# Graph 2's first three neighbour levels gathered in node order, its lists sorted by TensorE, and new orders of slots 0 to 3

## The chip, the cores and the metric

One core of one Trainium2 chip runs the whole program. The metric is the time of one execution on the device in microseconds, the median of several runs. The profiled execution is a single one of them. Engines carry the profile's names: PE is TensorE, DVE is VectorE, ACT is ScalarE, POOL is GpSimd, SP only issues DMAs.

## What is computed

Eight graphs of 1024 nodes with 128 channels, each with an adjacency matrix of about 1% ones. Two layers follow one another, each on a normalized input and added to what came before.

```python
h = jnp.maximum(_layernorm(x, axis=-1), 0.0)
x = x + _L0_gnn_ref(adj, h, W, b)       # pooled neighbours
h = jnp.maximum(_layernorm(x, axis=-1), 0.0)
x = x + _L1_gnn_ref(h, adj, ...)        # attention
```

The first layer takes for each node its first 25 neighbours by number, the maximum over their rows (and over 0 if there are no more than 25), and then `relu([h, maximum] @ W + b)`. The second is attention of 8 heads of 16 channels, allowed where there is an edge in either direction or on the diagonal, with an output projection, two normalizations and a feed-forward part of 512 channels.

## The kernel before, in words

The attention of graph `g` is slot `g`, 32 steps long: four units (a half of the queries by a half of the heads) of eight key tiles. In a step TensorE computes the scores of one key tile for four heads and adds the mask (`scores`, L1680 and L1684), ScalarE takes the exponentials (`exps`, L1479), and TensorE multiplies those of the step before by the values (`contexts`, L1700). Scores of a step wait for the exponentials of the step before, as there is one buffer of them in PSUM. Everything else is hung on steps by hand: tables such as `RANK_AT`, `NEAR_AT`, `MASK_AT`, `PROJ_AT` and `aggregate_steps` say at which step TensorE and ScalarE do a piece for the graph before (output projection at steps 4 and 5, feed-forward, sums turned at steps 14 and 17 by `turn_sum`, L1759), for the next graph `f` (its rows `hl` turned at steps 18 and 19, the pooled maxima `ag` turned at step 20, L1587, the linear layer at 21 and 22, projections from 26) or for the one after it. Both engines execute in order: a piece whose input is late holds up the attention.

VectorE follows an order written out as a list of calls per slot (`first_slot`, `second_slot`, `middle`). Its calls are `list_tile` and `merge_pair` (the 25 smallest neighbours of a tile of nodes, from an adjacency tile that SP loads), `find_crowded`, `crowded_tiles`, `make_lists` and `list_ranks` (rank of a node by its number of neighbours, with a count made by TensorE in between), `pool_tile` (maximum over the gathered rows of a tile, L1020), `low_levels` (the first part of that for tile 0), `linear`, `context`, `residual`, `add_input` (L1066) and `finish` (second normalization and the result), and `first_norm`.

Pooling: nodes are sorted by degree, so that a tile of 128 nodes needs only as many gathers as its largest degree (`BASE`, at most 25). GpSimd issues each gather as an indirect DMA (`gather_tile`, L693): one neighbour for each of 128 nodes. For a graph from `AHEAD` on, here 2, it first scatters the eight tiles of lists to DRAM in rank order (`scatter_lists`, L666), reads them back (`load_lists`, L659), gathers, and scatters the maxima back to node order (`send`, L673) into `pooled_rows`, from where SP loads `ag` (`load_pooled`, L523). Gathers are paced by the scores (`PACE`): each waits for a given step. Graphs 0 and 1, which come before there is enough to hide this behind, are done differently: their first five levels are gathered in node order before the ranks are known (`gather_first`, L715), TensorE sorts the lists by a product with a one-hot matrix that VectorE writes into `keys` (`list_ranks`, L920; `sort_lists`, L1712; `sorted_lists`), and `join_first` (L963) takes the maximum of the two parts. The buffer of gathered rows, `nb_low`, has two halves, for even and odd tiles, so a tile waits until the one two before it is pooled.

GpSimd's queue before: graph 1's tiles and sends, `scatter_lists(2)`, `beta2(0)` (adds a bias, L722), `load_lists(2)`, graph 2's tiles with the sends two tiles behind, `scatter_lists(3)` and `beta2(1)` ahead of tile 7, `load_lists(3)`, the last two sends.

## Time and profile before

| | us |
|---|---|
| three runs | 1451.92, 1463.55, 1470.86 |
| median | 1463.55 |
| the profiled execution, its own time | 1462.72 |
| its span, first to last instruction | 1461.0 |
| PE busy in it | 1084.3 (74%) |
| DVE, ACT, POOL busy | 805.6, 799.0, 732.3 |

The span is cut into slots at the first exponential of each graph. A slot is judged by its length against slots with the same work, by the granted clock in it, and by the waits of PE, as PE carries the attention. A wait of another engine counts only where PE or the end of the slot stands behind it.

### The profile page before, as it was taken

To read this page: it belongs to the slowest core of one execution; us is meant where nothing else is said; L and a number is where in the kernel's file an instruction comes from. 1 tells how busy PE (TensorE), PEld (TensorE's weight loads), DVE (VectorE), ACT (ScalarE), POOL (GpSimd) and SP (SyncE) were. 2 spreads that over 40 slices of the span, in tenths; PEclk is the share of its full clock that TensorE was granted. 3 is DMA by queue.
4 is the path that set the end of the run, shared out by engine and by line. 5 is a ranking of instruction groups with operands and counts; after the bars stand their busy time and mean duration, and the time that the engine had idled before them with its cause. 6 is when DMAs were issued, how large, how long until landed. Compare 5 with 4: busy or idle time off the path is not lost.

```text
span 1461.0 us, 28227 instructions
## 1 busy us (share of the span) xinstructions
PE 1084.3 (74%) x10526; PEld 391.2 (27%) x10526; DVE 805.6 (55%) x2946; ACT 799.0 (55%) x1014; POOL 732.3 (50%) x741
## 2 busy tenths in 40 slices
PE   0025466689687668888788778987897769999883
PEld 0012221133222223223222323232233323433221
DVE  8655566637748454676486566666525342512414
ACT  2011144476554455666566666676575656686561
POOL 5763546636667665666566656665566562000000
PEclk9977678798898888999899999999899999999996
DMA  6322224414232424152313323332224121100000
GB/s 207 112 70 67 81 80 126 126 39 106 80 100 77 115 70 113 57 129 74 110 58 113 76 85 91 113 85 67 54 63 59 50 64 31 29 18 1 16 1 15
DMA packets 95153, 110.72 MB, mean 76 GB/s; under 512 B 17080, under 2 KB 75968, under 8 KB 94976
## 3 DMA queue, kind: packets, MB, share of 16 engines
q1 hardware_dynamic: 68352, 62.67, 13.9%
q0 software_dynamic: 22816, 44.61, 12.7%
q8 instruction: 98, 1.61, 0.5%
q10 hardware_dynamic: 3808, 1.19, 0.4%
q14 instruction: 79, 0.65, 0.1%
HBM read 91.10 MB, written 12.85 MB: 71 GB/s over the span
## 4 chain that ended last, share of the span: by engine, by line
PE 55%; ACT 17%; issue 9%; another core or an unknown queue 8%; DVE 7%; DMA 2%; POOL 1%; DVEq 0%; POOLq 0%; ACTq 0%; SPq 0%
PE sc L1680 19%; ACT probs L1479 16%; PE sc L1684 12%; PE cb L1700 9%; PE m L1751 3%; PE m L1743 3%; PE sc L1722 1%; PE m L1610 1%; PE m L1587 1%; PE m L1785 1%; PE m L1615 1%; DVE cand L834 1%; DVE keys L830 1%; PE m L1773 1%
## 5 line engine op out<-in xcount | busy, mean ns | idle before, releaser
L1479 ACT ACTIVATE probs<-sc 128x1024 f32<-128x1024 f32 x512 | 499.9, 1022 | 428.0 <-PE sc L1684 323.4
L693 POOL DMA_INDIRECT nb_low<-h_rows,lsorted x474 | 464.4, 980 | 337.9 <-PE sc L1684 143.3
L1700 PE MATMUL cb<-probs,va 128*17 128x512 f32 x2048 | 301.3, 642 | 6.4 <-issue 5.4
L1680 PE MATMUL sc<-q_near,k_g 32*128 32x512 f32 x1024 | 158.9, 692 | 94.7 <-ACT probs L1479 79.3
L1680 PE MATMUL sc<-q_far,k_g 32*128 32x512 f32 x1024 | 154.0, 672 | 98.1 <-ACT probs L1479 88.6
L1020 DVE TENSOR_REDUCE agg<-nb_low 128x128 f32<-128x1024 f32 (+10 forms) x58 | 95.2, 1641 | 57.9 <-DMA nb_low<-h_rows,lsorted 27.2
L1684 PE MATMUL sc<-barred,negident 32*32 32x512 bf16 x4096 | 121.2, 404 | 7.2 <-issue 7.2
L1471 ACT ACTIVATE barred<-m 128x512 bf16<-128x512 f32 x128 | 73.5, 605 | 77.9 <-PE m L1615 39.8
L715 POOL DMA_INDIRECT nb_low<-h_rows,first_lists x80 | 79.9, 999 | 56.4 <-issue 22.2
L834 DVE MAX8 cand<-keys 128x8 f16<-128x128 f16 x512 | 105.3, 279 | 2.2
L1684 PEld LDWEIGHTS sc<-barred,negident 32*32 32x32 bf16 x4096 | 36.6, 88 | 220.5 <-issue 220.5
L1490 ACT ACTIVATE m<-keys 128x1024 fp8e5<-128x1024 f16 x64 | 67.0, 1057 | 37.4 <-DVE keys L830 30.6
L830 DVE SCALAR_TENSOR_TENSOR keys<-adj_t,prio 128x1024 f16<-128x1024 int32 x64 | 78.0, 1219 | 11.9 <-DVEq L1027 5.2
L1680 PEld LDWEIGHTS sc<-q_near,k_g 32*128 32x128 f32 x1024 | 42.7, 195 | 151.9 <-ACT probs L1479 120.6
L1680 PEld LDWEIGHTS sc<-q_far,k_g 32*128 32x128 f32 x1024 | 41.6, 190 | 151.7 <-ACT probs L1479 130.6
L673 POOL DMA_INDIRECT pooled_rows<-agg,lsorted x56 | 60.1, 1074 | 31.8 <-DVEq L1029 16.7
L666 POOL DMA_INDIRECT neighbour_lists<-lst,rank_i x48 | 51.1, 1064 | 48.0 <-DVE rank_i L914 27.7
L1066 DVE SCALAR_TENSOR_TENSOR turned<-m,b2c,turned 128x512 f32<-128x512 f32 x16 | 12.0, 748 | 109.0 <-PE m L1751 108.5
L1743 PE MATMUL m<-turned,w1T 128*128 128x512 f32 x128 | 65.6, 636 | 1.0 <-ACT turned L1463 1.0
L1751 PE MATMUL m<-wide_tiles,w2T 128*128 128x512 f32 x128 | 63.8, 623 | 0.0
L693 POOL DMA_INDIRECT nb_high<-h_rows,lsorted x46 | 46.5, 1011 | 23.0 <-issue 10.7
L1118 DVE TENSOR_REDUCE amax<-m 128x1 f32<-128x512 f32 x32 | 21.9, 690 | 64.0 <-ACT k_g L1509 25.3
(179 smaller groups left out, 1408.7 us busy)
## 6 DMA issues: line engine op xcount, KB each, us to landing
adj_t<-in_adj_dram SPq DMA_DIRECT2D x64, 512.0 KB
nb_low<-h_rows,lsorted POOLq DMA_INDIRECT x474
xh<-in_x_dram SPq DMA_DIRECT2D x8, 512.0 KB
h_rows<-xh SPq DMA_DIRECT2D x8, 512.0 KB
hl<-h_rows SPq DMA_DIRECT2D x8, 512.0 KB
x<-in_x_dram SPq DMA_DIRECT2D x16, 256.0 KB
out_dram<-h2T SPq DMA_DIRECT2D x16, 256.0 KB
ag<-pooled_rows SPq DMA_DIRECT2D x7, 512.0 KB
```

Source lines behind the costliest of these rows:

```text
L693: pool.indirect_dma_start(out=dst, out_offset=None, in_=h_rows[0:(f + 1) * (N + 1), :], in_offset=bass.IndirectOffsetOnAxis(ap=lsorted[:, ...
L715: pool.indirect_dma_start(out=first_slots(t)[:, k, :], out_offset=None, in_=h_rows[0:(f + 1) * (N + 1), :], in_offset=bass.IndirectOffsetO ...
L830: nc.vector.scalar_tensor_tensor(out=keys[:, t, :], in0=adj_t[:, t % 2, :], scalar=0.0, in1=prio[:, :], op0=ALU.not_equal, op1=ALU.mult).t ...
L834: ch.step(nc.vector.max(cand[:, t, 8 * c:8 * c + 8], keys[:, t, c * CW:(c + 1) * CW]))
L1020: ch.link(nc.vector.tensor_reduce(a, first.rearrange("p k c -> p c k"), AX.X, ALU.max))
L1471: nc.scalar.activation(barred[:, kt, half * HALF:(half + 1) * HALF], m[:, bank, :], ACT.Relu, bias=1.0, scale=-1.0).then_inc(done, 1)
L1479: nc.scalar.activation(probs[:, i % 2, 2 * pair:2 * pair + 2, :], sc[:, 2 * pair:2 * pair + 2, :], ACT.Exp, scale=SCALE).then_inc(s_probs, 1)
L1680: nc.tensor.matmul(sc[:, a, :], k[part, :], q[part, :], start=True, stop=False)
L1684: last = nc.tensor.matmul(sc[c * SPAN:(c + 1) * SPAN, a, :], negident[b, b], barred[b, kt, qh * HALF:(qh + 1) * HALF], start=False, stop=True)
L1700: last = nc.tensor.matmul(cb[a * SPAN:a * SPAN + VW, :], va[:, u % 2, a, kt, :], probs[:, i % 2, a, :], start=(kt == 0), stop=(kt == T - 1))
L1743: nc.tensor.matmul(m[:, bank, :], w1T[:, k * P:(k + 1) * P], turned[:, half * HALF:(half + 1) * HALF], start=True, stop=True).then_inc(s_h ...
L1751: last = nc.tensor.matmul(m[:, half, :], w2T[:, k, :], hid[:, k, :], start=(k == 0), stop=(k == FC - 1))
```

## The change

`AHEAD` becomes 3. Graph 2 is gathered as graphs 0 and 1 are, with three levels in node order instead of five, all of them in steps 20 to 27 of slot 0 (`first_paced`), and the rest from step 28 to step 14 of slot 1 (`PACE_2`). Its lists are sorted by TensorE at step 25 of slot 0, into one PSUM bank (`SORT_BANK`), so `scatter_lists(2)` and `load_lists(2)` go. `pool_third` reduces the three levels of four tiles at once into `ag`; the sorted part comes back into `hl` instead of `ag`, after graph 2's own rows were turned out of it, and `join_first(2)` takes the maximum of both into `ag`. The joins count on a semaphore of their own. The sends of graph 2's last tiles come before `scatter_lists(3)`. The ranks of graphs 2 to 5 move to other steps (`RANK_AT`), near masks, masks and projections of slots 0 and 1 too, and in slots 0 to 3 the calls of DVE and the DMAs of SP have new orders, written out by slot. From slot 4 on the loops are as before.

```diff
-PACE_2 = [(25, 3, 0, 31), (32, 3, 1, 35), (35, 3, 1, 38), (38, 3, 1, 41), (41, 3, 1, 43), (43, 3, 1, 45), (45, 3, 2, 47), (49, 3, 0, 50)]
+PACE_2 = [(28, 3, 0, 33), (33, 3, 0, 36), (35, 3, 0, 38), (38, 3, 0, 40), (40, 3, 0, 42), (42, 3, 0, 44), (44, 3, 0, 45), (45, 3, 0, 46)]
...
-SCATTER_PACE = {2: 20, 3: 47}
+SCATTER_PACE = {3: 46}
...
 FIRST = 5
-AHEAD = 2
-SORT_BANK = (2, 1)
+FIRSTS = (FIRST, FIRST, 3)
+AHEAD = len(FIRSTS)
+LAG = 2
+SORT_BANK = [(2, 1), (2, 1), (2, 2)]
...
-RANK_AT = {0: (-2, 3, 7, 8), 1: (0, 0, 2, 4), 2: (0, 19, 21, None), 3: (1, 11, 12, None)}
+RANK_AT = {0: (-2, 3, 7, 8), 1: (0, 0, 2, 4), 2: (0, 22, 23, 25), 3: (1, 15, 16, None), 4: (2, 10, 12, None), 5: (3, 5, 8, None)}
...
                 def load_pooled(f):
                     sent(f + 1)
-                    sp.wait_ge(s_aT_ready, 2 * f)
-                    sp.dma_start(ag[:, :, :], rows_of(pooled[f % 2])).then_inc(s_ag_in, 16)
+                    if f == 2:
+                        sp.wait_ge(s_hT_ready, 2 * (f + 1))
+                    else:
+                        sp.wait_ge(s_aT_ready, 2 * f)
+                    sp.dma_start(pooled_back(f)[:, :, :], rows_of(pooled[f % 2])).then_inc(s_ag_in, 16)
...
+                def third_slot():
...
+                    store_half(1, 0)
+                    load_x1_half(3, 0)
+                    load_shift(2, 1)
+                    load_list_tile(5, 2)
+                    store_half(1, 1)
+                    load_x1_half(3, 1)
+                    load_list_tile(5, 3)
+                    load_pooled(3)
...
+            def first_paced(f, t, k):
+
+                return 2 * (20 + (FIRSTS[f] * t + k) // 3 if f == 2 else (FIRSTS[f] * t + k - EARLY_FIRSTS) // 3)
...
                 def gather_first(f, t):
 
                     pool.wait_ge(s_first_lists, TH * f + t // 2 + 1)
-                    if t >= 4:
+                    if f == 2:
+                        pool.wait_ge(s_pooled, T * f - 1 + t // TH)
...
                         for t in range(T):
                             gather_first(f, t)
+                        if f == 2:
+                            beta2(0)
                     else:
...
                         send(f, T - 1)
+                    if f == AHEAD - 1:
                         scatter_lists(f + 1)
                         beta2(f - 1)
-                    if f:
+                    if f >= AHEAD - 1:
                         if f + 1 < B:
-                            if f == 1:
-                                pool.wait_ge(s_turned, T)
-                            for k in range(AGGS) if f > 1 else ():
+                            for k in range(AGGS):
                                 pool.wait_ge(s_pooled_out[k], 16 * T // AGGS * (f - 1))
                             load_lists(f + 1)
...
+                def pool_third(half):
+
+                    dve.wait_ge(s_aT_ready, 4)
+                    tiles = range(half * TH, (half + 1) * TH)
+                    for t in tiles:
+                        dve.wait_ge(s_pool[t], 16 * (tile_landings(1, t) + FIRSTS[2]))
+                    rows_in = nba[:, half, 0:TH * FIRSTS[2], :].rearrange("p (t k) c -> p t c k", t=TH)
+                    nc.vector.tensor_reduce(ag[:, half * TH:(half + 1) * TH, :], rows_in, AX.X, ALU.max).then_inc(s_first_pooled, 1)
...
-                def second_slot():
-                    wide_maxima(1, 0)
-                    low_levels(2)
-                    pool_tile(2, 0)
+                    pool_tile(2, 1)
                     list_tile(3, 4)
-                    context(0, 3)
+                    residual(0, (0, 1))
+                    pool_tile(2, 2)
                     list_tile(3, 5)
-                    pool_tile(2, 1)
+                    pool_tile(2, 3)
                     merge_pair(4)
-                    residual(0, (0, 1))
                     list_tile(3, 6)
-                    pool_tile(2, 2)
+                    pool_tile(2, 4)
                     list_tile(3, 7)
                     find_crowded()
+                    pool_tile(2, 5)
+                    add_input(0, 0)
                     merge_pair(6)
-                    pool_tile(2, 3)
                     context(1, 0)
+                    pool_tile(2, 6)
                     crowded_tiles(3)
                     make_lists(3)
-                    pool_tile(2, 4)
+                    pool_tile(2, 7)
+                    finish(0, 0)
+                    wide_maxima(1, 1)
+                    add_input(0, 1)
                     list_ranks(3)
-                    list_tile(4, 0)
-                    add_input(0, 0)
-                    first_norm(4)
-                    finish(0, 0)
-                    pool_tile(2, 5)
-                    list_tile(4, 1)
-                    merge_pair(0)
-                    wide_maxima(1, 1)
-                    pool_tile(2, 6)
-                    add_input(0, 1)
-                    list_tile(4, 2)
+                    join_first(2)
                     finish(0, 1)
                     context(1, 1)
-                    pool_tile(2, 7)
+                    list_tile(4, 0)
+                    linear(2)
+                    list_tile(4, 1)
+                    bias_ahead(2)
+                    merge_pair(0)
+                    largest(2, 0)
+                    context(1, 2)
+                    first_norm(4)
+                    largest(2, 1)
+                    list_tile(4, 2)
+                    largest(2, 2)
                     list_tile(4, 3)
+                    largest(2, 3)
+                    products(2)
+                    flag(2)
                     merge_pair(2)
+                    low_levels(3)
+                    pool_tile(3, 0)
...
+                def third_slot():
...
+                    pool_tile(3, 4)
+                    crowded_tiles(4)
+                    make_lists(4)
+                    context(2, 0)
+                    list_ranks(4)
+                    add_input(1, 0)
+                    pool_tile(3, 5)
+                    list_tile(5, 0)
+                    finish(1, 0)
+                    pool_tile(3, 6)
+                    list_tile(5, 1)
+                    wide_maxima(2, 1)
+                    add_input(1, 1)
+                    merge_pair(0)
+                    finish(1, 1)
+                    context(2, 1)
+                    pool_tile(3, 7)
+                    first_norm(5)
+                    linear(3)
...
+                    flag(3)
+                    list_tile(5, 5)
+                    merge_pair(4)
+                    low_levels(4)
+                    pool_tile(4, 0)
...
+                def fourth_slot():
...
+                    finish(2, 0)
+                    wide_maxima(3, 1)
+                    add_input(2, 1)
+                    list_tile(6, 3)
+                    finish(2, 1)
+                    context(3, 1)
+                    merge_pair(2)
+                    pool_tile(4, 7)
+                    first_norm(6)
+                    linear(4)
...
-                        refill(bank)
+                    for h, bank in enumerate(SORT_BANK[r]):
+                        if h == 0 or bank != SORT_BANK[r][0]:
+                            refill(bank)
                         for t in range(TH):
```

## Rows read from the trace of the kernel before

**Rows 1.** Page, first line: the span of the profiled execution.
```profile
span 1461.0 us, 28227 instructions
```

**Rows 2.** Stretches of slots 0 to 4: length, busy time of PE, PEld, DVE, ACT, POOL; granted clock; DMA.
```profile
194.30:362.30 168.00, 129.41 (x1294) 40.45 (x1295) 101.71 (x406) 97.33 (x125) 87.92 (x85) 0.84 0.33 89
362.30:558.80 196.50, 143.21 (x1298) 50.43 (x1302) 120.84 (x424) 101.47 (x129) 124.88 (x123) 0.86 0.30 89
558.80:708.90 150.10, 126.17 (x1298) 45.17 (x1295) 95.12 (x352) 99.09 (x126) 92.04 (x91) 0.97 0.33 92
708.90:863.90 155.00, 125.70 (x1298) 44.85 (x1301) 100.42 (x365) 98.81 (x126) 96.18 (x96) 0.97 0.34 90
863.90:1014.10 150.20, 126.65 (x1298) 46.34 (x1299) 96.91 (x359) 98.78 (x126) 92.26 (x93) 0.97 0.34 92
```

**Rows 3.** Waits of PE in slot 1: total us, times, longest.
```profile
PE m L1587 <- DMA ag<-pooled_rows: 6.7, 1, 6.7
...
PE m L1759 <- DVE turned L1066: 4.0, 1, 4.0
```

**Rows 4.** Chain of waits in slot 1: start, us, what the time went to.
```profile
477.02 3.22 DMA pooled_rows<-agg,lsorted
480.38 3.96 DMA ag<-pooled_rows
...
491.64 4.62 another core or an unknown queue
...
536.54 6.50 another core or an unknown queue
```

**Rows 5.** Timeline of DVE, end of slot 1: start, us, instruction; L1020 pools tile 7.
```profile
475.13 1.26 DVE L1020 TENSOR_REDUCE agg<-nb_low 128x128 f32<-128x640 f32 x1
...
479.85 0.35 DVE L844 MAX8 vals<-cand 128x8 f16<-128x64 f16 x2
...
482.19 1.23 DVE L830 SCALAR_TENSOR_TENSOR keys<-adj_t,prio 128x1024 f16<-128x1024 int32 x1
```

**Rows 6.** Waits of POOL in slot 0.
```profile
POOL neighbour_lists L666 <- DVE rank_i L914: 17.5, 1, 17.5
```

**Rows 7.** Timeline of POOL: gathers, in brackets the idle time before.
```profile
59.64 1.25 POOL L715 DMA_INDIRECT nb_low<-h_rows,first_lists  x1 [0.31 <-issue]
...
343.65 0.95 POOL L693 DMA_INDIRECT nb_low<-h_rows,lsorted  x1 [0.30 <-issue]
```

**Rows 8.** Timeline of PE, slot 2, steps 17 to 20.
```profile
641.09 0.61 PE L1759 MATMUL m<-identf,turned 128*128 128x128 f32 x4
...
650.29 0.65 PE L1587 MATMUL m<-identf,hl 128*128 128x128 f32 x4
...
654.87 1.10 PE L1587 MATMUL m<-identf,ag 128*128 128x128 f32 x8
```

**Rows 9.** Timeline of DVE, slot 0: the two halves of `join_first(1)`.
```profile
307.35 1.29 DVE L963 TENSOR_TENSOR ag<-ag,h 128x512 f32<-128x512 f32 x2
```

**Rows 10.** Timeline of PE, slot 1: scores of two steps.
```profile
380.93 2.09 PE L1680 MATMUL sc<-q_near,k_g 32*128 32x512 f32 x8 [4.21 <-ACT probs L1479]
...
387.83 1.14 PE L1680 MATMUL sc<-q_near,k_g 32*128 32x512 f32 x8
```

**Rows 11.** Timeline of PE, slot 0: half of graph 1's list sort.
```profile
217.90 0.95 PE L1712 MATMUL m<-lst,keys 128*128 128x27 f16 x32
```

**Rows 12.** Timeline of DVE, prologue: the eight comparisons of `list_ranks(0)`.
```profile
58.66 3.30 DVE L920 TENSOR_SCALAR keys<-prio,cnt 128x1024 f16<-128x1024 f16 x8 [1.23 <-DVE cnt L916]
```

**Rows 13.** Timeline of SP, slot 2: issue of the load of `ag`.
```profile
628.21 0.38 SPq L523 DMA_DIRECT2D ag<-pooled_rows  x1
```

**Rows 14.** Timeline of DVE, slots 2 and 3: the first instruction after `context`.
```profile
650.22 1.18 DVE L830 SCALAR_TENSOR_TENSOR keys<-adj_t,prio 128x1024 f16<-128x1024 int32 x1
...
802.20 1.18 DVE L830 SCALAR_TENSOR_TENSOR keys<-adj_t,prio 128x1024 f16<-128x1024 int32 x1
```

**Rows 15.** Timeline of PE, slot 3: transposes of the aggregates.
```profile
806.89 1.09 PE L1587 MATMUL m<-identf,ag 128*128 128x128 f32 x8
```

More of the change, by code:

```diff
@@ L1258, in first_slot @@
                     list_ranks(2)
-                    join_first(1)
+                    linear(1)
+                    sorted_lists(2)
+                    bias_ahead(1)
+                    pool_third(0)
+                    largest(1, 0)
+                    largest(1, 1)
+                    pool_third(1)
+                    largest(1, 2)
+                    largest(1, 3)
+                    products(1)
+                    context(0, 2)
+                    flag(1)
                     first_norm(3)
-                    linear(1)
                     list_tile(3, 0)
@@ new lines, in fourth_slot @@
+                def fourth_slot():
+                    wide_maxima(3, 0)
+                    pool_tile(4, 1)
+                    list_tile(5, 6)
+                    context(2, 3)
+                    pool_tile(4, 2)
+                    list_tile(5, 7)
+                    find_crowded()
+                    merge_pair(6)
+                    crowded_tiles(5)
+                    make_lists(5)
+                    residual(2, (0, 1))
+                    pool_tile(4, 3)
+                    list_ranks(5)
+                    list_tile(6, 0)
+                    pool_tile(4, 4)
+                    context(3, 0)
+                    list_tile(6, 1)
+                    pool_tile(4, 5)
+                    add_input(2, 0)
+                    merge_pair(0)
+                    list_tile(6, 2)
+                    pool_tile(4, 6)
+                    finish(2, 0)
[4 more added lines that the diff above has]
+                    context(3, 1)
+                    merge_pair(2)
+                    pool_tile(4, 7)
+                    first_norm(6)
+                    linear(4)
+                    list_tile(6, 4)
+                    bias_ahead(4)
+                    largest(4, 0)
+                    context(3, 2)
+                    list_tile(6, 5)
+                    largest(4, 1)
+                    merge_pair(4)
+                    largest(4, 2)
+                    low_levels(5)
+                    largest(4, 3)
+                    products(4)
+                    flag(4)
+                    pool_tile(5, 0)
+                    list_tile(6, 6)
+                    pool_tile(5, 1)
+                    list_tile(6, 7)
+                    merge_pair(6)
+                    pool_tile(5, 2)
```

234 lines of the change are left out of this document (160 added, 74 removed).

## The prediction

> **What bounds the kernel now.** I read the page first for the span [rows 1], then the table by stretches, cut where the exponentials of one graph's attention end and those of the next begin [rows 2]. What is to be seen there: the eight attention slots are not alike. Slots 2 to 4 take 150.1, 155.0 and 150.2 us, mean 151.8. Slot 0 takes 168.0 and slot 1 takes 196.5, though the number of matmuls is the same (1294 and 1298 against 1298). So slot 1 has 44.7 us more than its neighbours for the same TensorE work, and the change is aimed at the graph that is pooled in it, graph 2. The granted clock of TensorE says the same in another way: 0.86 in slot 1, 0.97 in slots 2 to 4.
>
> Third, the waits of TensorE in slot 1 [rows 3]: 6.7 us for `ag`, the pooled rows of graph 2 on their way back from DRAM, and 4.0 us for `turned`, which VectorE had not yet written. TensorE executes in order, so while it waits for graph 2 at step 20 it does none of graph 1's attention. Fourth, the chain [rows 4] tells how that wait comes about: VectorE pools tile 7 of graph 2 [rows 5], 475.13 to 476.39; the scatter to `pooled_rows` takes until 480.38, the load back until 484.34, and TensorE goes on at 484.62. From the end of the last tile's pooling to TensorE's start are 484.62 - 476.39 = 8.2 us. This 8.2 us is the figure to remember. The chain also has stretches that no record explains (4.62 and 6.50 us are the longest two, both in slot 1).
>
> Fifth, GpSimd: in slot 0 it stands still for 17.5 us until VectorE has the ranks of graph 2's nodes [rows 6], because graph 2's lists must be scattered to DRAM in rank order and read back before any neighbour can be gathered. A gather costs it 0.95 + 0.30 = 1.25 us [rows 7].
>
> **The change, part by part.**
>
> *Graph 2 without the scatter.* Eight scatters of lists and one load go from GpSimd's queue between graph 1 and graph 2. In their place 24 gathers in node order (three levels of eight tiles) are issued in steps 20 to 27 of slot 0, inside the stretch where GpSimd stood still. The number of gathers hardly changes (24 + 48 by `base_of`, where it was 72), so 24 x 1.25 = 30 us of the queue move ahead of the ranks. The sorted gathers are paced to end at step 14 of slot 1 instead of step 18, and the last two sends now come before graph 3's scatter (eight instructions and `beta2`, more than 10 us) instead of behind it. So tile 7 is pooled some five steps before step 20. What is late next: `load_pooled(2)` now lands in `hl`, and on SP it waits until TensorE has turned graph 2's own rows out of `hl` at step 19. In slot 2 that turning ends at 650.94 and TensorE reaches the aggregates at 654.87 [rows 8], 3.9 us later; the load needs 4.0 [rows 4] and the first half of `join_first` about 0.65 (1.29 for two [rows 9]) plus 0.3 of signalling. That leaves a wait of 1.1 us in place of the 6.7. Queued behind the waiting load on SP are `store_half(0, 1)`, half of `x1` and two adjacency tiles; nothing needs those before `linear(2)` at step 22, so I price that at nothing, and at 2 us if the half of `x1` were late. Of the 4.0 us for `turned` I keep 2.5 as an estimate between 0 and 4.0: in the new order of slot 1 VectorE still has `crowded_tiles(3)`, released by TensorE at step 15, two tile stages and `finish(0, 0)` ahead of `add_input(0, 1)`.
>
> *What slot 1 then takes.* Its work is that of slots 2 to 4, mean 151.8, and to that come 1.1 + 2.5 of waits and two steps at the lower clock (below, 2.0 each): 159.4. Gain 196.5 - 159.4 = 37.1. Bounds: nothing of the rest of slot 1 goes away except the two named waits with their low-clock steps, 10.7 - 3.6 + 4.0 = 11 us; or all of it, 44.7. I take the value near the upper end, because the rows of three neighbouring slots with the same work agree within 5 us.
>
> *The clock.* A step's scores take 2.09 us at the half clock, after an idle of 4.21 us, and 1.14 at the full one [rows 10], 0.95 more; the value products add about as much, an estimate. So I count 2.0 us for one step at 1.2 GHz behind a wait. From the granted clock [rows 2], slot 1 spent (1 - 0.86) / 0.5 = 28% of 196.5 = 55 us at 1.2 GHz, slot 2 6% = 9 us. The Trainium skill (TensorE: Matmul & The Clock Gate, Terms) puts the penalty at the throttled time times one minus the granted share. By that rule slot 1's 55 us cost 27 and slot 2's 9 cost 4, and the total would be 1451 instead of 1444 (rival E); no row here separates the two, since a low stretch holds idle time as well.
>
> *Slot 0.* New on TensorE is the sort of graph 2's lists, 2 x 0.95 = 1.9 us [rows 11], at step 25. New on VectorE are eight comparisons, 3.30 us [rows 12], and `pool_third` twice, about 3 us each as an estimate (a reduction of 640 elements takes 1.26 [rows 5], these have 1536). They stand where two list tiles (an `adj_t` comparison of 1.23 and eight searches each) and a merge, 482.19 - 479.85 = 2.3 [rows 5], stood before, so VectorE has little more to do; the cover is that `largest` and `bias_ahead` of graph 1 follow only at steps 27 to 28. If that cover is gone, every microsecond shows at step 28 or 30. Beside the comparisons a gather of GpSimd takes 1.25 instead of 0.95 us [rows 7], which the pacing of one tile per step hides. Price of slot 0: +1.9, between 0 and 8 (`pool_third(1)` waiting for tile 7's gathers, with the projections behind it). The near masks move to steps 17 to 21 and the graph 1 products one step earlier, with the same instructions; I cost that at nothing.
>
> *The new orders of slots 2 and 3.* This is where I expect a loss. Before, tile 7 of graph 3 is pooled well ahead and SP issues the load of `ag` at 628.21 [rows 13], 27 us before TensorE needs it. In the new third slot `pool_tile(3, 7)` comes on VectorE behind `finish(1, 1)` and `context(2, 1)`, as it did in slot 1 before. `finish(1, 1)` can't begin until TensorE has turned the sums at step 17, which ends at 641.70 [rows 8], and VectorE is through with both at 650.22 [rows 14]. Then come the tile, 1.3, and the 8.2 from above: 659.7, where TensorE stands at 654.87. Wait 4.8 us. In the fourth slot a `merge_pair`, 2.3 us, comes in between as well: 802.20 [rows 14] + 2.3 + 1.3 + 8.2 = 814.0 against 806.89 [rows 15], a wait of 7.1 us. Each with one step at the lower clock: 6.8 + 9.1 = 15.9 us. Bounds: 11.9 without the clock, and 25.1 if an unexplained stretch of 4.6 follows each, as one did behind the wait in slot 1 [rows 4]. Behind the waiting TensorE stands the whole of the attention. Slots 4 to 7 and the prologue keep their orders and the same work: nothing.
>
> *Sum.* Profiled execution 1462.7, of which the span is 1461.0. 1462.7 + 1.9 - 37.1 + 15.9 = 1443.4. The profiled execution lies 0.8 under the median of the runs, 1463.55, so the median to expect is 1444.
>
> **The rivals.**
>
> *B, no new wait in slots 2 and 3.* If VectorE gets to tile 7 in time after all (TensorE itself slower between steps 17 and 20 than the 13.2 us from 641.70 to 654.87 [rows 8]), the 15.9 goes: 1428. Against it: 8.5 (641.70 to 650.22) + 1.3 + 8.2 = 18.0 us have to fit into 13.2.
>
> *C, slot 1 does not become like its neighbours.* If its long steps belong to the unexplained stretches [rows 4] and not to graph 2's lateness, only 11 us are won: 1462.7 + 1.9 - 11 + 15.9 + 0.8 = 1470. For it: the two longest stretches come after or at steps that have no wait for graph 2.
>
> *D, slower: GpSimd becomes the bound of slots 2 and 3.* `low_levels(3)` and `low_levels(4)`, which free the buffer for tile 2, move from about step 20 to behind `flag`, at the very end of slots 1 and 2. So tiles 2 to 7 (45 gathers by `base_of`), eight sends and eight scatters, 61 x 1.25 = 76 us, all fall in the next slot ahead of step 20, which TensorE reaches 654.87 - 558.8 = 96 us into it. And graph 4's ranks come only at step 12. From there, 58 us in (12.4 steps of 150.1 / 32 = 4.7), eight scatters, five gathers, three sends and the 8.2 make 58 + 20 + 8.2 = 86, before any wait of a landing. About 10 us are spare. Every microsecond beyond that lengthens the slot by one. It decides at 17.6 us per slot (35.2 in all eats the gain), and at 32 per slot the kernel is slower by 2%. With 25 per slot: 1478.
>
> *E, the low clock explains slot 1.* Slot 1 has 55 - 9 = 46 us more at 1.2 GHz than slot 2 [rows 2]. If all of them go and TensorE does the same work at 2.4 GHz in half the time, 23 us are won, and with the two waits (10.7 - 3.6 = 7) 30: 1462.7 + 1.9 - 30 + 15.9 + 0.8 = 1451. For it: the long idle before the slow scores [rows 10]. Against it: TensorE does not work through all of its low time.
>
> **How the numbers follow.** Forecast 0.38, B 0.15, C 0.22, D 0.12, E 0.13. The likeliest is 1444, its own range 1432 to 1458. The range that holds 8 in 10 reaches to B below and to C above, 1426 to 1474; it leaves out the rest of D and the lower part of B. About 2% (29 us) is what a measurement of this kernel can tell from no change, so faster means under 1434, slower over 1493. Faster: most of B and a quarter of the forecast, 0.25. Slower: the upper part of D, 0.05. The rest, 0.70, is within 2%.
>
> **What would show it.** Slot 1 near 159 us with a granted clock above 0.9, no wait for `ag` over 3 us in it, and GpSimd's wait for ranks in slot 0 filled with gathers of `first_lists`. In slots 2 and 3 a wait of TensorE for `ag` of about 5 and 7 us, with VectorE's tile 7 ending some 8 us before it ends. Slot 0 within 8 us of 168. The forecast is wrong if slot 1 stays above 175 (C), if slots 2 and 3 stay at 150 to 155 (B), or if in them GpSimd's last send, and not VectorE's `finish`, is what the tile stands behind (D).

## The result, and the profile after

The changed kernel takes 1625.65 us (median of 10 runs, 1620.63 to 1631.52), the kernel before 1457.43 in the same session: 1.1149 times as long, 95% interval 1.1109 to 1.1189. The forecast was 1444, range 1426 to 1474, with 0.05 for slower. It was wrong, by far and in sign.

The stretches of slots 0 to 4 in the profile after (columns as in [rows 2]):

```profile
span 1625.7 us, 28368 instructions
...
195.30:365.50 170.20, 126.21 (x1361) 42.76 (x1359) 95.36 (x348) 93.65 (x117) 93.61 (x93) 0.85 0.29 80
365.50:552.00 186.50, 144.96 (x1294) 50.48 (x1294) 111.33 (x436) 101.64 (x128) 88.21 (x85) 0.88 0.27 78
552.00:772.00 220.00, 145.65 (x1302) 49.82 (x1302) 102.22 (x394) 102.18 (x135) 91.03 (x92) 0.81 0.24 70
772.00:1031.30 259.30, 156.38 (x1296) 51.61 (x1294) 117.23 (x403) 100.06 (x127) 117.46 (x118) 0.77 0.23 64
1031.30:1178.20 146.90, 121.92 (x1294) 44.64 (x1294) 92.22 (x334) 98.52 (x128) 90.58 (x91) 0.99 0.35 92
```

Against [rows 2]: slot 0 +2.2, slot 1 -10.0, slot 2 +69.9, slot 3 +104.3, slot 4 -3.3. Slots 2 and 3 hold the whole loss, with 1302 and 1296 matmuls where there were 1298. GpSimd is busy for 91 of 220 us in slot 2, so it is not the bound.

The waits of PE in slots 1, 2 and 3, one line of each answer:

```profile
PE m L1977 <- DVE turned L1167: 5.9, 1, 5.9
...
PE m L1804 <- DMA ag<-pooled_rows: 7.5, 1, 7.5
...
PE m L1804 <- DMA ag<-pooled_rows: 10.5, 1, 10.5
```

The two waits for `ag` that the forecast put at 4.8 and 7.1 us are there, with 7.5 and 10.5. They explain 18 us of 174. Where the rest is, the lengths of the steps show (a step runs from one score tile's first exponential to the next tile's; 4.7 us on average in slot 2 before). In slot 2, step 0 takes 38.4 us, steps 9 and 10 take 14.4 and 9.5, steps 20 and 21 take 14.1 and 21.4. In slot 3, step 1 takes 37.1, step 10 28.5, steps 20 and 21 18.3 and 22.8, the last two 12.8 and 23.3. What happens in the first of these, 551.8 to 590: timeline of POOL, then busy time of two stretches ahead of it and in it (columns as above), then the timelines of PE, DVE and ACT in it.

```profile
551.82 1.02 POOL L782 DMA_INDIRECT nb_low<-h_rows,lsorted  x1 [26.00 <-DVE agg L1081]
...
583.70 0.94 POOL L782 DMA_INDIRECT nb_low<-h_rows,lsorted  x1 [0.30 <-issue]
```

```profile
531.00:551.00 20.00, 17.88 (x205) 7.11 (x198) 18.99 (x78) 17.20 (x22) 0.00 (x0) 1.00 0.05 12
...
556.00:586.00 30.00, 9.03 (x15) 1.28 (x14) 15.06 (x43) 1.19 (x2) 22.88 (x24) 0.56 0.32 98
```

```profile
556.26 0.41 PE L1901 MATMUL sc<-barred,negident 32*32 32x512 bf16 x2 [0.76 <-issue]
...
568.60 1.01 PE L1917 MATMUL cb<-probs,va 128*17 128x512 f32 x1 [1.81 <-issue]
...
573.50 0.27 PE L1832 MATMUL m<-ident,m 128*128 128x128 fp8e5 x1 [2.21 <-issue]
575.62 0.27 PE L1832 MATMUL m<-ident,m 128*128 128x128 fp8e5 x1 [1.84 <-issue]
578.41 0.26 PE L1832 MATMUL m<-ident,m 128*128 128x128 fp8e5 x1 [2.52 <-issue]
...
570.28 0.22 DVE L936 MAX8 vals<-left 128x8 f16<-128x64 f16 x1
572.81 0.23 DVE L936 MAX8 vals<-left 128x8 f16<-128x64 f16 x1 [2.31 <-remote]
...
577.71 0.23 DVE L936 MAX8 vals<-left 128x8 f16<-128x64 f16 x1 [2.51 <-remote]
580.51 0.23 DVE L936 MAX8 vals<-left 128x8 f16<-128x64 f16 x1 [2.57 <-remote]
...
590.43 1.94 ACT L1698 ACTIVATE probs<-sc 128x1024 f32<-128x1024 f32 x2 [23.32 <-remote]
```

GpSimd has stood for 26.00 us until VectorE's `low_levels(3)` (L1081), now at the end of the slot, freed a buffer. Then it issues 27 indirect transfers one behind the other, 0.30 us apart: the scores that they are paced by are past, so the pace no longer holds them. In these 30 us PE runs 15 matmuls (205 in the 20 quiet us), the last ones 2.1 to 2.8 us apart, with "issue" as what it waited for; VectorE's searches have 2.3 to 2.6 us of idle time before them; ScalarE stands for 23.32 us. The granted clock is 0.56 in this stretch, mostly the lower of its two levels (1.2 GHz), after PE has gone idle; it was 1.00 in the stretch ahead.

These waits of ScalarE and VectorE are not for instructions. "Remote" marks a wait that a semaphore ended, with no instruction that gives it ending shortly before. The scores for ScalarE's step end at 556.67 and the value products at 569.61, by TensorE's rows (ends of matmuls are modelled), and yet the exponentials begin at 590.43, behind the last gather of the run (585.9). The trace records the updates of the scores' semaphore at 590.40 and 590.50. VectorE shows the same, step by step: the search at 572.81 waits for VectorE's own semaphore, whose update is recorded at 572.79, and the search before it had ended at 570.50. In all of slot 2 ScalarE's exponentials wait 58.9 us more in this way than before, first before, then after (us, times, longest):

```profile
ACT probs L1479 <- remote: 5.8, 6, 2.4
...
ACT probs L1698 <- remote: 64.7, 8, 23.3
```

The DMA queues of the same two stretches (packets, MB, share of 16 engines):

```profile
q1 hardware_dynamic: 464, 0.21, 4.0%
q8 instruction: 2, 0.03, 0.7%
...
q0 software_dynamic: 775, 1.59, 18.1%
q1 hardware_dynamic: 1814, 1.35, 14.1%
q14 instruction: 1, 0.01, 0.1%
```

The 16 DMA engines are two thirds idle in the run. Queues q8 and q14 bring instructions; q8 has 2 packets in the 20 quiet us and none in the 30 of the run. That looks like engines starved of instructions, but is no sign of it: over the whole execution q8 has 98 packets, one for 216 of TensorE's 21180 matmuls and weight loads, and between its packets at 554.2 and 598.5 TensorE has only 173 of them. A TensorE that stands needs no packet.

Runs of 15 and more back-to-back indirect transfers are in slot 2: 27, 15 and 24, together 66; in slot 3: 30, 23, 26 and 24, together 103. The excess over before is 69.9 and 104.3 us, the waits for `ag` in it: about 1 us for each. In slots 2 and 3 before, the longest run is 6.

### The profile page after: what moved, and what is told of

It reads as the page before. It is cut to its first block, busy times and chain, and to the rows that moved or that the text cites. A ratio compares the mean times of both kernels' runs of the same rounds, so it can differ in the third digit from the quotient of the medians.

```text
span 1625.7 us, 28368 instructions
## 1 busy us (share of the span) xinstructions
PE 1131.9 (70%) x10590; PEld 404.2 (25%) x10590; DVE 811.5 (50%) x2966; ACT 799.6 (49%) x1014; POOL 720.7 (44%) x732
## 4 chain that ended last, share of the span: by engine, by line
PE 46%; another core or an unknown queue 19%; ACT 18%; issue 8%; DVE 8%; DMA 1%; DVEq 0%; SPq 0%; ACTq 0%
PE sc L1897 15%; ACT probs L1698 15%; PE sc L1901 9%; PE cb L1917 8%; PE m L1961 3%; PE m L1969 3%; PE m L1804 1%; DVE cand L926 1%; PE m L2003 1%; PE sc L1940 1%; PE m L1827 1%; DVE keys L922 1%; PE m L1832 1%; ACT m L1709 1%
## 5 line engine op out<-in xcount | busy, mean ns | idle before, releaser
L782 POOL DMA_INDIRECT nb_low<-h_rows,lsorted x450 | 443.4, 985 | 443.3 <-PE sc L1901 182.5
L1917 PE MATMUL cb<-probs,va 128*17 128x512 f32 x2048 | 314.8, 643 | 19.5 <-issue 18.4
L1901 PE MATMUL sc<-barred,negident 32*32 32x512 bf16 x4096 | 138.9, 407 | 30.8 <-issue 30.3
L806 POOL DMA_INDIRECT nb_low<-h_rows,first_lists x104 | 104.4, 1003 | 76.7 <-issue 28.2
L1827 PE MATMUL m<-m,ident 128*128 128x512 fp8e5 x128 | 54.5, 426 | 25.3 <-ACT barred L1690 13.6
L1832 PE MATMUL m<-ident,m 128*128 128x128 fp8e5 x512 | 56.1, 232 | 22.7 <-issue 22.7
L1199 DVE SCALAR_TENSOR_TENSOR x<-m,x 128x512 f32<-128x512 f32 x16 | 11.0, 690 | 113.0 <-remote 81.6
```

The source lines that it names most:

```text
L782: pool.indirect_dma_start(out=dst, out_offset=None, in_=h_rows[0:(f + 1) * (N + 1), :], in_offset=bass.IndirectOffsetOnAxis(ap=lsorted[:, ...
L806: pool.indirect_dma_start(out=first_slots(f, t)[:, k, :], out_offset=None, in_=h_rows[0:(f + 1) * (N + 1), :], in_offset=bass.IndirectOffs ...
L1901: last = nc.tensor.matmul(sc[c * SPAN:(c + 1) * SPAN, a, :], negident[b, b], barred[b, kt, qh * HALF:(qh + 1) * HALF], start=False, stop=True)
L1917: last = nc.tensor.matmul(cb[a * SPAN:a * SPAN + VW, :], va[:, u % 2, a, kt, :], probs[:, i % 2, a, :], start=(kt == 0), stop=(kt == T - 1))
```

## The experiments

The theory: back-to-back indirect transfers of GpSimd stall PE, DVE and ACT, and the change causes them, since work that frees buffers came later and the gathers overran their pace. The rivals: lateness itself (GpSimd or the pooling as the bound), the waits for `ag`, the new orders on SyncE and the sort.

**e1_low_early**: three `low_levels` and two first tiles earlier (the lines of graph 3; those of graphs 4 and 5 likewise).

```
                     linear(2)
+                    low_levels(3)
                     list_tile(4, 1)
                     bias_ahead(2)
+                    pool_tile(3, 0)
...
                     merge_pair(2)
-                    low_levels(3)
-                    pool_tile(3, 0)
```

> The changed kernel with low_levels(3), low_levels(4) and low_levels(5) back to right behind linear(2), linear(3) and linear(4), and pool_tile(3, 0) and pool_tile(4, 0) behind the two bias_ahead; nothing else is touched. Theory (back-to-back gathers of GpSimd stall the other engines, about 1 us lost for each gather of an unbroken run): the run of 27 at the start of slot 2, that of 30 at the start of slot 3 and that of 24 at its end fall back to the pace of the scores, so slot 2 goes from 220 to about 190 us and slot 3 from 259 to about 205; 1545 us, range 1525 to 1565. The runs behind the late pool_tile(3, 7) and (4, 7) stay. Rival, the join's waits for ag at step 20: untouched here, 1615 to 1626. Rival, the list sort and the new bank orders in slots 0 and 1: untouched too, 1620 to 1626.

Measured: 1606.06 us, ratio 1.1039 (1.0986 to 1.1093). A miss for the theory's number: 20 us gained, not 80. Step 0 of slot 2 became short, but step 1 took 25.1: the run of 27 turned into one of 19, because GpSimd next waited for `pool_tile(3, 1)`, which was late too. So the runs moved to the next late tile. Slots 2 and 3 took 213.5 and 222.1, but slot 4, which had been 146.9, took 169.9: a run of 21 now lies in it.

**e2_before_unpaced**: the kernel before, pace off for two graphs.

```
-                            if f:
+                            if f and f not in (5, 6):
                                 pool.wait_ge(s_scores, paced(f, t, k))
```

> The kernel before, with the waits for s_scores taken out of the gathers of graphs 5 and 6 alone, so that they run as soon as lists and buffers allow: nothing comes later than it did, but the gathers stand back to back. Theory: slots 3 to 5 grow by about 45 us for each graph (some 45 of its 90 gathers in unbroken runs at about 1 us each), 1550 us, range 1510 to 1600. Rival, lateness itself (GpSimd or the pooling as the bound, the pace only a means): nothing is late, 1450 to 1465.

Measured: 1583.97 us, ratio 1.0880 (1.0827 to 1.0932). Slots 3 to 5, 461.3 us before:

```profile
705.00:903.20 198.20, 137.92 (x1298) 47.49 (x1300) 97.93 (x358) 99.11 (x126) 94.78 (x95) 0.85 0.27 70
903.20:1124.60 221.40, 153.32 (x1298) 50.01 (x1302) 99.40 (x358) 99.69 (x126) 91.79 (x93) 0.80 0.23 62
1124.60:1299.70 175.10, 130.49 (x1303) 46.33 (x1301) 67.93 (x208) 94.79 (x117) 93.98 (x97) 0.89 0.23 51
```

The same instructions with waits taken away take 594.7 us, 133 more. Nothing is later by its own order, so lateness is out as the sole cause. The loss is larger than I expected (90), since nearly all gathers came in runs (32, 30, 17, 17 and seven of 7 to 10).

**b1_gathers, b2_other_work, b3_pauses, b4_other_pauses**: the cost by itself. In slot 7 of the kernel before GpSimd has nothing to do until the end. There it gets idle work that starts at given steps; its results go nowhere.

```
+                def one(k, rows=P):
+                    pool.indirect_dma_start(out=spot(k)[0:rows, :], out_offset=None, in_=h_rows[0:B * (N + 1), :],
+                                            in_offset=bass.IndirectOffsetOnAxis(ap=lsorted[0:rows, (B - 1) % 2, k % T, 0:1], axis=0)).then_inc(s_bench, 16)
...
+                for n, count in ((3, 4), (8, 8), (14, 16)):
+                    at_step(n)
+                    for k in range(count):
+                        one(k)
+                    all_landed()
```

> The kernel before with idle gathers added on GpSimd in slot 7, where it has none of its own: 4 back to back from step 3, 8 from step 8, 16 from step 14, and 18 at 3 to a step from step 23; their rows go to buffers that nobody reads any more. Theory: the 4 cost under 1 us, the 8 about 5, the 16 about 13, the 18 spread ones under 1; slot 7 from 122.5 to about 141 us. Rival, bytes or DMA engines: cost goes with the count alone, the 18 spread ones as much as the 16. Rival, no effect of gathers by themselves (the stalls come from waits of this program): 122 to 124.

b2_other_work has these in its place:

```
+                for k in range(8):
+                    nc.gpsimd.tensor_tensor(nba[:, 0, 0:T, :], nba[:, 0, 0:T, :], nba[:, 1, 0:T, :], ALU.add).then_inc(s_bench_sums, 1)
...
+                    pool.dma_start(spot(k), h_rows[k * P:(k + 1) * P, :]).then_inc(s_bench, 16)
...
+                    one(k, 16)
```

> The kernel before with other idle work on GpSimd in slot 7: 8 sums over 128x1024 (about 2.4 us each, 19 us) from step 2, 16 plain row loads of 64 KB from GpSimd's queue, back to back, from step 11, 16 gathers of 16 rows each from step 21. Theory (the issue of indirect transfers is what stalls the others): sums under 1 us, plain loads under 2 us, the narrow gathers about as many us as they keep GpSimd busy. Rival, a busy GpSimd of any kind: the sums cost about 13 us. Rival, bytes: plain loads about 13 us, narrow gathers under 2.

b3_pauses and b4_other_pauses put one of these behind every third or fifth gather:

```
+                    nc.gpsimd.memset(nbb[:, 4:4 + wide, :], 0.0).then_inc(s_bench_sums, 1)
...
+                    pool.wait_ge(s_bench, landed[0])
...
+                        pool.value_load(lsorted[0:1, (B - 1) % 2, k % T, COUNT:COUNT + 1], min_val=0, max_val=S)
```

> The kernel before with idle gathers in slot 7 as in b1_gathers, 16 each time, but with something between them after every third: from step 2 a clearing of 128x128, from step 11 a clearing of 128x1024, from step 21 a wait until the gathers so far have landed. 16 without a pause cost 14.9 us, 18 at 3 to a step 5.1. Theory (the others starve only while gathers follow each other without a break): the landing waits cost under 4 us, the wide clearing under 6, the small one between 4 and 12. Rival (each gather takes a fixed time from the others, pauses or not): 12 to 15 us in all three.

> The kernel before with idle gathers in slot 7, 16 each time: from step 2 with a clearing of 128x512 after every third, from step 11 with a clearing of 128x1024 after every fifth, from step 21 with the read of a list's count into a register after every third. With a clearing of 128x1024 (0.95 us) after every third 16 cost 0.3 us, with one of 128x128 (0.23 us) 17.4 us. Theory (the others need a break of some length, once in a while): every fifth costs under 5 us, the shorter clearing between 0 and 10; the register read, which keeps GpSimd's sequencer busy, as long as the clearing of 128x512 if only the break between gathers counts. Rival (it is the number of gathers in a row that counts, not the break): the clearing of 128x512 costs 15 or more as that of 128x128 did, and every fifth half of that.

Measured in one execution each, as the sum of the steps touched less the same steps before (slot 7 in all: +28.6, +17.6, +19.4, +41.2; the expectations quote 14.9, 5.1, 0.3 and 17.4 from a slightly different cut):

| GpSimd in slot 7 | it takes, us | steps longer by, us |
|---|---|---|
| 4 gathers back to back | 4.8 | 3.7 |
| 8 | 9.7 | 5.1 |
| 16 | 19.7 | 15.1 |
| 18, three to a step | 26.2 | 4.7 |
| 16 gathers of 16 rows in place of 128 | 18.1 | 17.6 |
| 8 sums of 128x1024 | 19.4 | 0.0 |
| 16 plain loads of 64 KB, back to back | 8.6 | 0.0 |
| 16; clearing of 128x128 (0.23 us) after every third | 20.7 | 17.2 |
| 16; of 128x512 (0.55 us) after every third | 22.3 | 14.1 |
| 16; of 128x1024 (0.98 us) after every third | 24.4 | 0.2 |
| 16; of 128x1024 after every fifth | 22.5 | 9.3 |
| 16; wait for the landing after every third | 28.2 | 1.9 |
| 16; register read after every third | 19.7 | 17.8 |

Two of these as stretches, b1_gathers' 16 and b3_pauses' 16 with the wide clearing (columns as above), and lines of ScalarE's waits beside them (us, times, longest), 1348.1 to 1371.5 and 1344.0 to 1368.4:

```profile
1348.10:1367.80 19.70, 13.68 (x81) 3.98 (x78) 3.59 (x21) 5.95 (x8) 15.11 (x16) 0.95 0.20 51
```

```profile
1344.00:1368.40 24.40, 24.29 (x196) 7.59 (x194) 4.83 (x24) 14.65 (x18) 19.97 (x21) 1.00 0.16 43
```

```profile
ACT probs L1509 <- remote: 11.8, 2, 10.0
...
ACT wide_tiles L1533 <- remote: 3.3, 2, 2.6
```

```profile
ACT probs L1525 <- PE sc L1730: 10.0, 6, 2.7
```

So it is the indirect transfer's issue that counts, not a busy GpSimd (sums: nothing), not bytes (plain loads of 64 KB each: nothing; 16 rows: as much as 128). The spread 18 cost a third of what 16 in a row do. A break has to be of some length: 0.23 us did nothing, 0.55 hardly anything, 0.98 after every third took all of the cost. (The register read made no break: the 16 took 19.7 us with it and without.) The same transfers moved the same bytes, but with the wide clearing PE ran 196 matmuls in 24.4 us, without it 81 in 19.7, and of ScalarE's waits the remote ones, 15.1 us, are gone. The granted clock was 0.95 beside the 16 that cost 15.1 us, so the clock is not what costs most of it. What in the chip holds the engines and their semaphores back is not shown. Five expectations missed: four in a row cost 3.7 us, not under 1; the 18 spread ones 4.7, not under 1; the clearing of 128x128 left 17.2, not 4 to 12; that of 128x512 14.1, not under 10; and 128x1024 after every fifth 9.3, not under 5.

**e3_pooling_early**: VectorE's pooling of graphs 3 to 5 all back in its old places.

```
                     merge_pair(2)
-                    low_levels(3)
-                    pool_tile(3, 0)
+                    pool_tile(3, 2)
...
                     wide_maxima(2, 0)
-                    pool_tile(3, 1)
+                    pool_tile(3, 3)
...
                     add_input(1, 0)
-                    pool_tile(3, 5)
+                    pool_tile(3, 7)
                     list_tile(5, 0)
                     finish(1, 0)
```

Ahead of these, `low_levels(3)`, `pool_tile(3, 0)` and `(3, 1)` stand behind `linear(2)`; graphs 4 and 5 are moved likewise.

> The changed kernel with VectorE's pooling of graphs 3, 4 and 5 put back to where the kernel before has it: low_levels behind linear, tiles 0 to 2 by the end of the slot before, 3 to 7 spread over the slot with 7 ahead of finish. Slots 0 and 1 up to linear(2), SyncE's orders and the list work are those of the changed kernel. Theory (gathers come late because the pooling that frees their buffers is late, then stand back to back and stall the others): slots 2 and 3 fall from 220 and 259 to 150 to 175 us each, in all 1460 us, range 1440 to 1500. Moving the three low_levels and tile 0 alone gained 20 us, because the runs only moved to the tiles behind them. Rival, the join's waits for ag at step 20: they shrink as tile 7 is early, 1600 to 1612. Rival, SyncE's orders, the bank orders or the list sort: 1600 to 1626.

Measured: 1515.81 us, ratio 1.0426 (1.0344 to 1.0509). A miss, above the range of 1440 to 1500. Slots 2 and 3, with SyncE's orders of the change:

```profile
557.10:743.00 185.90, 141.39 (x1298) 47.95 (x1294) 103.33 (x395) 102.54 (x135) 90.81 (x91) 0.86 0.28 80
743.00:912.30 169.30, 133.48 (x1298) 47.33 (x1294) 103.38 (x382) 99.66 (x128) 96.37 (x94) 0.92 0.31 85
```

Of the excess in slots 2 and 3, 174 us, 124 are gone, and the longest runs left in them are 13 and 9: the position of the pooling on VectorE started the long runs. The rivals that leave it alone (1600 and more) are out.

**e4_breaks**: the changed kernel, orders as they are, with breaks that make GpSimd later still.

```
+BREATHING = (3, 4, 5)
...
+                    for _ in range(1 if n > 5 else 2):
+                        nc.gpsimd.memset(buf[:, j:j + n, :], 0.0).then_inc(s_breath, 1)
+                        breaths[0] += 1
+                        pool.wait_ge(s_breath, breaths[0])
...
+                            if k < base_of(f, t):
+                                breath(f, i, k)
+                            elif f in BREATHING and (k - base_of(f, t)) % 3 == 2:
+                                pool.wait_ge(landed, 16 * (k - base_of(f, t) + 1))
```

> The changed kernel, every order as it is, but in the gathers of graphs 3, 4 and 5 GpSimd clears free slots of the tile's own buffer (128x1024, about 1 us) after every third gather in a row, and where no slots are free waits until the gathers so far have landed; so do the scatters of these graphs' lists. In idle tests such a break took the cost of 16 gathers from 14.9 to 0.3 us. GpSimd needs some 35 us more for each graph, so every gather comes later than in the changed kernel. Theory (the unbroken run is what stalls the others): slots 2 and 3 fall from 220 and 259 to 165 to 200 us, 1520 us, range 1480 to 1560. Rival (late gathers are what costs, GpSimd or the pooling is the bound): later still, 1626 to 1690.

**e8_later_pace**: the changed kernel with other pace constants, and nothing else.

```
-PACE_3 = [(19, 4, 0, 24), (24, 4, 0, 26), (27, 4, 0, 29), (29, 3, 0, 31), (32, 3, 0, 34), (35, 3, 1, 37), (38, 3, 0, 39), (43, 3, 2, 45)]
+PACE_3 = [(20, 3, 0, 28), (28, 3, 0, 31), (32, 3, 0, 35), (35, 3, 0, 38), (38, 3, 0, 41), (41, 3, 0, 43), (43, 3, 0, 45), (46, 3, 0, 48)]
-SCATTER_PACE = {3: 46}
+SCATTER_PACE = {3: 49, 4: 77, 5: 104}
-                pace = {1: PACE_1, 2: PACE_2, 3: PACE_3}.get(f, PACE)
+                pace = {1: PACE_1, 2: PACE_2, 3: PACE_3, 4: PACE_3}.get(f, PACE)
```

> The changed kernel with nothing but its pace constants changed: the gathers of graphs 3 and 4 wait for later scores (tile 0 from step 20 of the slot two before its own, where it really starts, 3 to a step, tile 2 from the slot's end on), the scatters of lists 3, 4 and 5 likewise. No gather can come earlier by it, most come later. Graph 5 keeps its pace, so its late run of 26 at step 20 of slot 3 stays. Theory (the pace has to hold where the gathers really fall): the runs of 27, 15 and 24 in slot 2 and of 30 and 23 in slot 3 go, some 90 us gained; 1535 us, range 1505 to 1565. Rival (lateness, GpSimd or the pooling as the bound): 1626 or slower.

Measured: e4_breaks 1527.53 us, ratio 1.0450 (1.0400 to 1.0500); e8_later_pace 1534.71, ratio 1.0525 (1.0487 to 1.0564). Slots 1 to 3 of each:

```profile
365.20:539.10 173.90, 134.61 (x1294) 47.26 (x1294) 111.76 (x434) 101.51 (x128) 94.98 (x95) 0.92 0.29 83
539.10:722.50 183.40, 139.66 (x1302) 47.61 (x1302) 106.23 (x395) 102.57 (x135) 113.71 (x118) 0.88 0.30 84
722.50:906.90 184.40, 140.28 (x1298) 49.73 (x1294) 114.24 (x376) 99.86 (x127) 126.67 (x133) 0.90 0.30 84
```

```profile
364.80:537.80 173.00, 138.47 (x1298) 48.41 (x1294) 109.14 (x430) 101.39 (x129) 87.11 (x84) 0.90 0.29 83
537.80:705.90 168.10, 133.17 (x1302) 47.30 (x1294) 103.96 (x396) 101.84 (x135) 91.73 (x92) 0.90 0.32 92
705.90:937.40 231.50, 156.23 (x1296) 50.97 (x1294) 116.54 (x403) 99.84 (x127) 116.44 (x118) 0.80 0.27 72
```

These two decide against lateness: both only hold GpSimd back, and both gain more than 90 us (e8_later_pace lands on its 1535). In e4_breaks GpSimd is busy for 22.7 us more in slot 2 (113.71 against 91.03) and the slot is 36.6 shorter; slot 4, behind them, takes 171.4 in place of 146.9. In e8_later_pace slot 2 loses 51.9 us by constants alone; slot 3 keeps runs of 17, 26 and 24, the last two of graph 5, whose pace was left, and the long steps are there (20.7; 18.3 and 22.8; 11.4 and 24.8).

**e5_early_and_breaks, e7_last_tile_late, e6_before_breaks**: mends on top of mends. e5 is e3_pooling_early with the breaks of e4_breaks and `BREATHING = (3, 4)`. e7 is e5 with tile 7 of graph 3, and likewise of graph 4, moved back:

```
-                    pool_tile(3, 7)
                     list_tile(5, 0)
                     finish(1, 0)
...
                     context(2, 1)
+                    pool_tile(3, 7)
```

e6 is the kernel before with breaks at its own short runs:

```
+BREAKS = {1: (0, 1, 2, 3, 4, 5, 6, 7), 3: (0, 1, 2, 3), 4: (3,), 5: (3,), 6: (3,), 7: (3,)}
+BREAKS_OF_LISTS = (2,)
```

> Both mends together: VectorE's pooling of graphs 3 to 5 where the kernel before has it (as in e3_pooling_early, 1516 us) and breaks after every third gather in graphs 3 and 4. Theory: of the runs that e3_pooling_early still has (16 gathers in step 21 of slot 1, 13 in step 17 of slot 2, the scatters, 9 to 11 a few times) most of the cost goes, some 50 us, against some 10 for GpSimd's own longer time: 1470 us, range 1440 to 1500. Rival (the rest of the excess is lateness): 1516 to 1550.

> As e5_early_and_breaks (1518 us), but with VectorE's pooling of tile 7 of graphs 3 and 4 left where the changed kernel has it, behind context at step 20, in place of ahead of finish. In e5_early_and_breaks VectorE stood 24.6 us at tile 7 of graph 3 for gathers that GpSimd issues behind the scatter of graph 4's lists, and TensorE 21.6 us behind it (step 17 of slot 2: 27.1 us). Theory (what is left there is plain lateness of gathers behind the late ranks of graph 4): step 17 falls to about 8 us, the waits for ag at step 20 grow to 10 or so; 1500 us, range 1490 to 1512. Rival (still the back-to-back issue): step 17 stays at 20 us or more, 1512 to 1525.

> The kernel before with breaks (clearing free slots of the tile's own buffer, about 1 us, after every third gather) where its own trace has gathers or scatters back to back: all tiles of graph 1, tiles 0 to 3 of graph 3, tile 3 of graphs 4 to 7 (the first gathers of slots 3 to 6), and waits for the landing in the scatter of graph 2's lists. Theory (the same runs cost time in the kernel before: steps of 12.1 and 11.0 us in slot 0, 13.6, 10.3 and 11.2 in slot 1, 8.1 to 10.4 at the start of slots 2 to 5): some 35 us gained, a few lost to later gathers; 1425 us, range 1405 to 1445, ratio 0.965 to 0.99. Rival (those steps come from something else): 1455 to 1475.

Measured: e5 1518.22 us, ratio 1.0372 (1.0313 to 1.0430); e7 1527.90, 1.0504 (1.0451 to 1.0558); e6 1460.16, 1.0028 (1.0009 to 1.0047). None of the three gained what the theory said: e5 and e6 ended in their rivals' ranges and e7 above both of its own. So what is left there is not the runs alone. In e5 it is plain lateness, a wait of VectorE and one of PE behind it in slot 2:

```profile
DVE agg L1144 <- DMA nb_low<-h_rows,lsorted: 37.6, 3, 24.6
```

```profile
PE m L2000 <- DVE turned L1190: 21.6, 1, 21.6
```

VectorE stands at tile 7 of graph 3, whose gathers GpSimd issues behind the scatter of graph 4's lists, whose ranks come only at step 12. In e7 that step fell from 27.1 to 5.5 us as expected, but graph 5, without breaks, then had 26 in a row at step 20 of slot 3 (16.8 and 24.1 us), and slot 3 took 194.4. In e6 the steps named became shorter, but for the first of slot 5 (step 5 of slot 0 went from 12.1 to 4.2), and others longer: GpSimd, held up by the breaks, came late to graph 2 and issued 15 in a row at steps 27 and 28 of slot 0 (10.6 and 12.1). That suggests that a break only pays where GpSimd has the time for it.

No kernel here beats the kernel before. With the longest runs gone, slots 1 and 2 of e8_later_pace take 341.1 us against 346.6 [rows 2]. That the late lists of graphs 4 and 5 take back what the change gains in slot 1 is a guess that no run here isolates.

## Why the prediction was wrong

**The step that failed** is "The new orders of slots 2 and 3", priced at 15.9 us and at most 25.1. Its sum held nothing but the two waits for `ag` and their low-clock steps; the moved `low_levels` and the late ranks stood in rival D alone, as time of GpSimd's queue. In fact a gather that comes after its paced step is not paced at all, and gathers in long runs cost the other three engines about 1 us each: slots 2 and 3 became 174 us longer, of which the two waits are 18. The forecast read the pace as a limit that hides work; it did not ask what happens when the work falls behind it. A hint was there: the unexplained stretches of [rows 4] begin in runs of 13 and 10 gathers in the kernel before (477.0 to 494.3 and 529.5 to 543.1). The second, in the timelines of PE and ACT:

```profile
534.97 0.43 PE L1684 MATMUL sc<-barred,negident 32*32 32x512 bf16 x16
...
543.07 1.02 ACT L1479 ACTIVATE probs<-sc 128x1024 f32<-128x1024 f32 x1 [6.52 <-remote]
```

The scores end at 535.40, and ScalarE stands until the run ends. Its exponentials wait 36.3 us in this way in slot 1 before, and 5.8 in slot 2. The forecast called the stretches unexplained and put them into a rival. A hint is no proof: in e6_before_breaks no run in slot 1 is longer than 9, and the slot still has 38.4 us of such waits and takes 192.1. What makes slot 1 of the kernel before long stays open.

**Slot 0**: +1.9 forecast, +2.2 measured. The agreement is luck: the forecast gave the sort of the lists as the one change, but step 22 became 6.4 us shorter, and steps 28, 23 and 30 became 4.1, 2.7 and 2.7 longer.

**Slot 1**: -37.1 forecast, -10.0 measured. The wait for `ag` is gone as said (no such row in slot 1). The wait for `turned` is 5.9, not 2.5. The step "its work is that of slots 2 to 4" failed: a run of 16 gathers makes step 21 16.0 us long, and with the runs broken or paced slot 1 is 173.9 and 173.0. So 13 us of the missing 27 go with that run (and with the scatter ahead of it, which e4 and e8 spread too), and 14 stay, step 17 (10.7 us, the wait for `turned`) among them. Rival C's condition, slot 1 above 175, came true.

**The waits for `ag`** in slots 2 and 3: right in place and cause, mis-sized: 7.5 and 10.5 in place of 4.8 and 7.1.

**Rivals B and E** fell: B's waits are there, and for E the granted clock of slot 1 rose from 0.86 to 0.88 only. **Rival D** named the right lines, the moved `low_levels` and the late ranks, and the wrong mechanism: it asked whether GpSimd has the time. It has; its waits from 500 to 1040:

```profile
POOL nb_low L782 <- PE sc L1901: 91.0, 11, 36.1
POOL nb_low L782 <- DVE agg L1081: 50.8, 2, 26.0
POOL pooled_rows L762 <- DVEq L1130: 49.1, 3, 25.6
```

By D the loss is one us per us of GpSimd's overrun, some 25 per slot; measured were 70 and 104, and holding GpSimd back made the kernel faster.

**The clock**: the forecast took 2.0 us for each new wait. The granted clock fell to 0.81 and 0.77 in slots 2 and 3, but behind the stalls: in 556 to 586 PE has 15 matmuls to run in 30 us, at either level. What the lower level cost in the steps behind the runs is not separated here. The Trainium skill (SBUF — State Buffer, Who interferes with whom) says, of the ports to that memory, that DMA never contends with a compute engine and that PE and ACT never wait on anyone. As to data the runs agree: loads of 64 KB back to back cost 0.0 us. Read as a rule for a kernel's time it fails here, and the measurement decides: 16 indirect transfers in a row made the steps beside them 15.1 us longer, and 17.6 with an eighth of the rows. Whether a port has a part in that, no run here shows.

## What to carry to other kernels

Cost an indirect transfer of GpSimd against all engines: three to a step of 4 us cost a quarter of a microsecond each, a run without a pause about one each. A pace written as waits for past events holds only as long as the work is on time; when you move whatever releases paced work, ask what it does when it comes late, and move the pace along. In a trace, look for single matmuls at even spacing with "issue" as their wait, beside waits of ScalarE and VectorE marked "remote", and see what GpSimd does there.

## What the runs showed of the hardware

Not expected: 16 indirect gathers back to back (19.7 us) lengthen the steps beside them by 15.1 us, and by 17.6 with 16 rows each in place of 128, while 19.4 us of sums on GpSimd and 16 plain loads from its queue cost 0.0. A break of 0.98 us after every third gather brings the cost to 0.2 us; one of 0.55 leaves 14.1. Beside the 16 ScalarE has 15.1 us of waits that end with a late semaphore; beside those with the wide clearing, and between 1310 and 1430 us of the kernel before, where there are no gathers, it has none. Packets of the instruction queue q8 follow TensorE's own count of instructions (98 for 21180), in runs of gathers too.
